# Embedding interaction tower: quarter matmuls for neighbouring stages, two swap buffers, weights at stage 12, a new order of folds and sums

**Trace summary.** The page is one execution under the profiler, slowest core; times in us unless marked ns, Lnnn a source line. Parts: engine busy times, 40 slices in busy tenths (PEclk is TensorE's granted clock), DMA queues, the critical chain, the costliest instruction groups (busy, mean ns, idle before and its releaser), DMA issues.

```text
span 239.4 us, 4038 instructions
## 1 busy us (share of the span) xinstructions
PE 219.4 (92%) x1148; PEld 88.5 (37%) x1148; DVE 165.4 (69%) x176; ACT 138.4 (58%) x1049; POOL 115.5 (48%) x122
## 2 busy tenths in 40 slices
PE   8899989999999999998889999998999982299995
PEld 3333333344424343424334443443342410043441
DVE  0899578677696988997958979999799970200100
ACT  0030010089984969583979699989999890000132
POOL 4777777777777772787657567711011110000000
PEclk9999999999999999999999999999999995579999
DMA  5894117231474641899999698989867999300000
GB/s 172 236 313 153 22 27 204 64 125 24 121 211 121 192 126 37 170 266 219 237 260 219 216 199 199 250 163 202 175 131 152 203 185 234 114 3 0 0 0 0
DMA packets 13161, 35.59 MB, mean 149 GB/s; under 512 B 4050, under 2 KB 4310, under 8 KB 11220
## 3 DMA queue, kind: packets, MB, share of 16 engines
q0 software_dynamic: 5344, 18.10, 37.1%
q1 hardware_dynamic: 6440, 15.58, 20.7%
q10 hardware_dynamic: 1356, 1.67, 2.5%
HBM read 16.45 MB, written 0.00 MB: 69 GB/s over the span
## 4 chain that ended last, share of the span: by engine, by line
PE 62%; DMA 16%; POOL 7%; issue 7%; DVE 4%; SPq 3%; ACT 1%; DVEq 0%
PE u_ps L818 19%; PE z_ps L848 10%; PE u_ps L773 9%; PE u_ps L571 7%; PE u_ps L804 7%; DMA gathered<-in_tbl,ids_sb 7%; POOL gathered L650 5%; DMA prod<-prod 4%; DMA b_sb<-in_b 3%; DVE prod L749 3%; PE t_ps L784 2%; PE u_ps L861 2%; DMA early<-in_hot_ids 2%; PE u_ps L814 2%; POOL prod L657 2%
## 5 line engine op out<-in xcount | busy, mean ns | idle before, releaser
L686 ACT ACTIVATE early<-early 128x64 f32<-128x64 f32 x512 | 122.5, 243 | 17.0 <-DVE early L749 15.2
L686 ACT ACTIVATION_READ_ACCUMULATOR early<-early 128x1 f32 x512 | 96.9, 189 | 0.0
L818 PE MATMUL u_ps<-factor,k_sb 64*128 64x512 f32 x160 | 79.9, 612 | 0.9 <-ACT factor L677 0.7
L819 PE MATMUL u_ps<-factor,k_sb 64*128 64x512 f32 x160 | 80.6, 616 | 0.0
L650 POOL DMA_INDIRECT gathered<-in_tbl,ids_sb x72 | 69.2, 961 | 21.9 <-issue 21.9
L749 DVE TENSOR_TENSOR prod<-u_ps,split 128x1024 f32<-128x1024 f32 x56 | 65.0, 1216 | 7.6 <-PE u_ps L819 7.6
L749 DVE TENSOR_TENSOR prod<-u_ps,factor 128x1024 f32<-128x1024 f32 x36 | 42.4, 1218 | 19.4 <-PE u_ps L816 9.1
L818 PEld LDWEIGHTS u_ps<-factor,k_sb 64*128 64x128 f32 x160 | 26.4, 185 | 45.4 <-issue 42.5
L749 DVE TENSOR_TENSOR early<-u_ps,quads 128x1024 f32<-128x1024 f32 x32 | 37.7, 1216 | 6.7 <-PE u_ps L804 6.7
L650 POOL DMA_INDIRECT quads<-in_tbl,ids_sb x32 | 33.0, 1032 | 12.0 <-issue 9.4
L657 POOL DMA_DIRECT2D prod<-prod x14 | 13.1, 937 | 44.2 <-DVE prod L749 44.0
(11 more groups left out here) (40 smaller groups left out, 110.4 us busy)
## 6 DMA issues: line engine op xcount, KB each, us to landing
prod<-prod POOLq DMA_DIRECT2D x14, 1024.0 KB, 9.2
k_sb<-in_kern SPq DMA_DIRECT2D x8, 768.0 KB, 7.5
split<-factor SPq DMA_DIRECT2D x48, 64.0 KB, 3.6
early<-in_hot_ids SPq DMA_DIRECT2D x6, 256.0 KB, 5.2
prod<-in_tbl ACTq DMA_DIRECT2D x6, 224.0 KB
gathered<-in_tbl,ids_sb POOLq DMA_INDIRECT x72, 4.5
swapped<-factor SPq DMA_DIRECT2D x8, 128.0 KB
w_sb<-in_w SPq DMA_DIRECT2D x1, 1024.0 KB, 10.8
```

The costliest lines, as they stand in the source:

```text
L686: last = act.activation(one, one, ACT.Copy, accum_out=batch_z[:, 2 * (w % 2) + t, z:z + 1])
L818: pe.matmul(u[:, 0, :], k[0:E, :], factor[0:E, J, :], start=True, stop=True)
L819: last = pe.matmul(u[:, 1, :], k[E:P, :], factor[E:P, J, :], start=True, stop=True)
```

**Timings so far.**

| What | Before |
|---|---|
| median of 3 runs | 240.93 us (240.04 to 243.8) |
| profiled execution, its own time | 241.18 us |
| span of the profile | 239.4 us |
| TensorE busy | 219.4 us, 92% |
| VectorE busy | 165.4 us, 69% |
| ScalarE busy | 138.4 us, 58% |
| GpSimd busy | 115.5 us, 48% |
| shares of the chain that ended last | TensorE 62%, DMA 16%, GpSimd 7% |

**Computes.**

```python
e = jnp.stack([tbl_f[ids[:, f]] for f in range(32)], axis=1)      # 512 x 32 x 64
p, q = e[:, row_idx, :], e[:, col_idx, :]                         # 496 pairs
z = jnp.einsum('bpe,fpe,bpf->bp', p, kernel, q)                   # 512 x 496
h = jnp.concatenate([z, dense_ctx], axis=1)                       # 512 x 512
h = jnp.maximum(h @ W_top1 + b_top1, 0.0)                         # 512 x 512
h = jnp.maximum(h @ W_top2 + b_top2, 0.0)                         # 512 x 256
y = h @ W_top3                                                    # 512 x 1
```

**Patch.** The first matmul of a "next" block, 64 rows by 128 columns, is split in two of 64 by 64. The tile for swapped fields has two halves used in turn, with a semaphore for each swap, and a swap waits for the block two swaps back. The transfers of the top layers' weights are issued with the moves of stage 12. In the planner, assumed durations change: a fold is ready for GpSimd 1.5 us later, and lands after 8.0 us instead of 6.0. A sum that begins a bank waits for the copy of the bank before. Each burst of sums has a limit, the open rounds spread evenly over the bursts that are left.

```diff
+WEIGHTS_AT = 12
-TURN_US, COPY_US = 0.6, 0.8
+TURN_US, COPY_US = 0.7, 0.8
-FOLD_US, FOLDED_US = 1.3, 6.0
+FOLD_US, FOLDED_US, FOLD_LATE_US = 1.25, 8.0, 1.5
...
-        pe = max(pe, ready[g]) + SUM_US
+        pe = max(pe, can_begin(g)) + SUM_US
         summed.append(g)
         if last_of_bank(g):
             steps.append(("bank", all_rounds[g].bank))
-            dve = max(dve, pe) + BANK_US
-
-    def add_sums(hold=0):
-        while len(pending) > hold and ready.get(pending[0], NEVER) <= pe:
+            dve = copied = max(dve, pe) + BANK_US
+
+    def can_begin(g):
+
+        return max(ready.get(g, NEVER), copied + SIGNAL_US if g and last_of_bank(g - 1) else 0)
+
+    def add_sums(hold, count):
+        while len(pending) > hold and count and can_begin(pending[0]) <= pe:
             add_sum()
+            count -= 1
...
-                folds.append((g, product[n]))
+                folds.append((g, product[n] + FOLD_LATE_US))
...
-            if pending and ready.get(pending[0], NEVER) <= pe:
+            if pending and can_begin(pending[0]) <= pe:
                 pe += SWITCH_US
-                add_sums()
+
+                add_sums(0, -(-(len(all_rounds) - len(summed)) * BURST_BLOCKS // (len(block) - n - 1)))
...
-        swapped = sb("swapped", [P, B])
+        swapped = sb("swapped", [P, 2, B])
...
-                if i:
-                    sp.wait_ge(u_ready, rests[i - 1] + 1)
-                sp.dma_start(swapped[0:E, :], factor[E:P, b, :]).then_inc(swapped_in, 16)
-                sp.dma_start(swapped[E:P, :], factor[0:E, a, :]).then_inc(swapped_in, 16)
+                if i >= 2:
+                    sp.wait_ge(u_ready, rests[i - 2] + 1)
+                sp.dma_start(swapped[0:E, i % 2, :], factor[E:P, b, :]).then_inc(swapped_in[i], 16)
+                sp.dma_start(swapped[E:P, i % 2, :], factor[0:E, a, :]).then_inc(swapped_in[i], 16)
...
+            moves.append((first_with(WEIGHTS_AT), "weights", 0))
             moves.sort()
...
             assert not moves
-            sp.dma_start(w1_sb[:, :, :], w1).then_inc(weights_in, 16)
-            sp.dma_start(w2_sb[:, :, :], w2).then_inc(weights_in, 16)
-            sp.dma_start(w3_sb[:, :], w3).then_inc(weights_in, 16)
-            sp.dma_start(b1_sb[:, :], b1).then_inc(weights_in, 16)
-            sp.dma_start(b2_sb[:, :], b2).then_inc(weights_in, 16)
...
                     elif kind == "next":
-                        pe.matmul(u[:, 0, :], k[0:E, :], factor[0:E, J, :], start=True, stop=True)
+                        pe.matmul(u[0:E, 0, :], k[0:E, 0:E], factor[0:E, J, :], start=True, stop=True)
+                        pe.matmul(u[E:P, 0, :], k[0:E, E:P], factor[0:E, J, :], start=True, stop=True)
                         pe.matmul(u[0:E, 1, :], k[E:P, 0:E], factor[E:P, m, :], start=True, stop=True)
                         last = pe.matmul(u[E:P, 1, :], k[E:P, E:P], factor[E:P, J, :], start=True, stop=True)
```

More of the change, by code:

```diff
@@ L255, in plan @@
     landed = {J: FIRST_HOT_US for J in HOT_STAGES}
-    turned, pe_turned, product, ready, folded, summed = {}, {}, {}, {}, {}, []
+    turned, pe_turned, product, ready, folded, summed, copied = {}, {}, {}, {}, {}, [], 0
     act_queue, batches, done, quarter, folds = [], 0, {}, 0, []
@@ L323, in add_sum @@
     def add_sum():
-        nonlocal pe, dve
+        nonlocal pe, dve, copied
         g = pending.pop(0)
@@ L332, in add_sum @@
             steps.append(("bank", all_rounds[g].bank))
-            dve = max(dve, pe) + BANK_US
-    def add_sums(hold=0):
-        while len(pending) > hold and ready.get(pending[0], NEVER) <= pe:
+            dve = copied = max(dve, pe) + BANK_US
[3 more added lines that the diff above has]
+        while len(pending) > hold and count and can_begin(pending[0]) <= pe:
             add_sum()
+            count -= 1
     def slot_free(n):
+        nonlocal pe
         if n not in round_at:
@@ L348, in slot_free @@
         if what == "sum":
+            if g not in summed:
+                pe += 2 * SWITCH_US
             while g not in summed:
@@ L361, in plan @@
                 lookup()
-            while len(pending) > 1 and max(pe, ready.get(pending[0], NEVER)) + SUM_US <= landed[todo[0]]:
+            while len(pending) > 1 and max(pe, can_begin(pending[0])) + SUM_US <= landed[todo[0]]:
                 add_sum()
@@ L365, in plan @@
             if block[n].J in turned:
-                add_sums(max(0, len(pending) - 1))
+                add_sums(max(0, len(pending) - 1), 1)
         free = slot_free(n)
@@ L479, in build @@
         hot_rows_in = sem("hot_rows_in")
-        swapped_in = sem("swapped_in")
+        swapped_in = [sem(f"swapped_in{i}") for i in range(len(RESTS))]
         split_in = [sem(f"split_in{i}") for i in range(len(FOLD_QUADS))]
@@ L602, in split_quad, with load_weights @@
                                      factor[first:first + E // 2, (a, b)[j // 2], :]).then_inc(split_in[i], 16)
+            def load_weights():
+                sp.dma_start(w1_sb[:, :, :], w1).then_inc(weights_in, 16)
+                sp.dma_start(w2_sb[:, :, :], w2).then_inc(weights_in, 16)
+                sp.dma_start(w3_sb[:, :], w3).then_inc(weights_in, 16)
+                sp.dma_start(b1_sb[:, :], b1).then_inc(weights_in, 16)
+                sp.dma_start(b2_sb[:, :], b2).then_inc(weights_in, 16)
             sp.dma_start(ids_sb[:, :, :], ids).then_inc(ids_in, 16)
@@ L621, in _ @@
                         swap_fields(i)
+                    elif what == "split":
+                        split_quad(i)
                     else:
-                        split_quad(i)
+                        load_weights()
                 if c < chunks:
@@ L806, in _ @@
                     elif kind == "rest":
-                        pe.wait_ge(swapped_in, 2 * 16 * (rests.index(n) + 1))
+                        i = rests.index(n)
+                        pe.wait_ge(swapped_in[i], 2 * 16)
                         a, b = RESTS[J][1]
-                        pe.matmul(u[0:E, 0, :], k[0:E, 0:E], swapped[0:E, :], start=True, stop=True)
-                        pe.matmul(u[E:P, 0, :], k[E:P, E:P], swapped[E:P, :], start=True, stop=True)
+                        pe.matmul(u[0:E, 0, :], k[0:E, 0:E], swapped[0:E, i % 2, :], start=True, stop=True)
+                        pe.matmul(u[E:P, 0, :], k[E:P, E:P], swapped[E:P, i % 2, :], start=True, stop=True)
                         pe.matmul(u[0:E, 1, :], k[E:P, 0:E], factor[E:P, b, :], start=True, stop=True)
```

**After the run.** New time over old: 0.9291, so faster.

| What | Before | After |
|---|---|---|
| median | 242.1 us (240.04 to 243.8, 4 runs) | 224.48 us (223.25 to 224.95, 4 runs) |
| ratio | | 0.9291, 95% interval 0.9198 to 0.9384 |
| span of the profile | 239.4 us | 223.1 us |
| TensorE busy | 219.4 us, 92% | 210.9 us, 95% |
| last two "rest" blocks, start of the first | 191.42 us | 189.10 us |

A second series with new runs of both kernels gave 225.51 against 241.21 us, ratio 0.9317 (0.9269 to 0.9366). Every ratio here is taken over the runs that lie within 1.5% of the fastest run of their kernel, every median over all runs.

What follows compares the result with a forecast made beforehand. TensorE was taken to bound the kernel, with the change acting hardest at its end. The terms 12.8 + 2.1 + 3 - 1.5 gave 16.4 us saved, so 224.5 us, between 219 and 231.

Steps and rivals of the forecast that it cites:

- The end: Last swapped matmuls and first top-layer matmuls on TensorE: waits and slow clock save 12.8 us, two late next blocks 2.1 us.
- the two waits and the slow clock: Near the end, 5.26 us for the field swap, 4.72 for weights, 0.96 and 1.83 of slow clock go: 12.8 us.
- two shorter blocks: The next blocks at 192.44 and 194.50 us, on the path, save 1.04 us each as quarters: 2.1 us.
- The wait for the weights: First top-layer matmuls wait 4.72 us for weights issued behind the swap; issuing them at stage 12 ends it.
- The weights' cost: 1.6 MB moved where DMA is busy 0.91: about 7 us of transfer, some 1.5 us reaching TensorE.
- case of no gain: Weights delay gathers and folds by 7 us, spread sums wait for folds, idle time lowers the clock: 238 us.
- The six other blocks of neighbouring stages: Next blocks before the last two: quarters save 6.2 us, half counted, 3 us, as VectorE, gathers and folds share the middle.
- The planner: GpSimd stands 44.0 us before folds; planning folds later should let lookups pass and hold the counted half; no term.

**Why the prediction was right in its total, and which of its steps were not.**

The forecast was 224.5 us between 219 and 231; measured were 224.48 and, in a second series, 225.51. That the first agrees to 0.02 us is luck: the forecast took its 16.4 us from 240.93, and the kernel before came out at 242.1 with one more run.

**Main cause.** TensorE in the kernel before stood still near the end because the transfer of two swapped fields waited for a block on TensorE to free its only buffer, and the weights of the top layers waited behind that swap in the same in-order queue. With the second swap buffer alone, everything else as before, the kernel took 230.76 instead of 241.58 us: 10.8 of the roughly 17 us that the whole change gained. The last swap then left at 160.0 us instead of 192.6, the weights at 162.9 instead of 194.1, and the waits of 5.26 and 4.72 us and the slow clock behind them were gone.

**The end: 12.8 us for the two waits and the slow clock plus 2.1 us for two shorter blocks, 14.9 us forecast.** From the third block with swapped fields to the end the kernel before took 47.98 us and the kernel after 34.00 with one more group of sums (0.99 us): 14.97 us less for the same work. The clock's share is read from rows: the sixteen matmuls that took 8.96 us took 7.13 without the idle time ahead of them.

**The wait for the weights, 4.72 us, to be ended by issuing them at stage 12: it ended, but this step was not needed.** In the kernel after the weights left at 118.8 us and TensorE did not wait for them. But the wait had come from the swap ahead of the weights, and the second buffer alone ends it: with the weights put back at the end of the queue and all else as after, the kernel took 221.00 us instead of 224.48, and no wait stood at its end. Moving them is a net loss.

**The weights' cost: 1.5 us forecast, 3.3 to 3.9 us measured.** This term was less than half of what it should have been. The 1.5 MB (1536 KB, the forecast's 1.6 MB) fell into a stretch, 118 to 145 us, in which the DMA share was 0.92 before and 1.02 after. Gathers landed in 8.8 instead of 5.2 us, TensorE waited 3.71 us for one of them, and then worked at the lower clock for a part of the next 15 us (mean 0.82). Around that stall the kernel after lost 6.2 us against the same kernel with the weights last; 2.15 of them it had gained before, mostly because the other had met the lower clock after a wait of 1.90 us, and 0.4 it made up later, which leaves 3.7 in the two profiles. The forecast's 1.5 us came from transfer time alone; the slow clock behind a wait, which it had counted at the end, it named for the middle only in its case of no gain. The Trainium skill says in DMA: Bandwidth & Descriptors, section "Issuing engines are not separate DMA queues", that transfers started by different engines run on the same 16 DMA engines and interleave. The landing times agree: with the weights issued by SyncE in that stretch, GpSimd's gathers landed 3.6 us later than in the kernel before, and its folds took 13.7 us instead of 8.4 in the same kernel with the weights last.

**The six other blocks of neighbouring stages: 3 us forecast.** With the quarter matmuls alone the third block with swapped fields started 1.5 us earlier (189.95 against 191.42) and the kernel took 2.5 us less. The reason given, that VectorE, gathers and folds share the middle, fits: TensorE's waits for folds rose from 1.7 to 2.7 us and for gathers from 1.9 to 2.6, and its mean granted clock from 120 to 150 us fell from 1.00 to 0.94. The two blocks near the end bring almost nothing alone (47.55 us from there to the end instead of 47.98), since the wait for the swap grows by 2.35 us; beside the second buffer the end forecast with them, 14.9 us, came out.

**The planner: no term forecast, 4.5 us measured alone.** This was the second term mis-sized. The forecast looked at GpSimd's 44.0 us before folds and expected lookups to get past. With the planner alone that wait total hardly moved (42.5), and the last lookup went out 3.3 us earlier without shortening TensorE's waits for gathers (1.8 us after 1.9). What the new order took away are TensorE's own waits for folds, 1.7 us to none, in a place that the forecast had not looked at. They are about half of the 3.2 us between the two profiles; where the rest of the 4.5 comes from stays open.

So the total owes part of its closeness to errors of opposite sign: the planner's gain was left out, and the weights were priced some 2 us too cheap. For the middle the forecast was 3 - 1.5 = 1.5 us, and the two profiles give 1.3; but behind that stand 5.0 us gained, as the kernel with the weights last shows, and 3.7 lost to the weights. Parts do not add up simply either. The three useful parts alone give 10.8 + 2.5 + 4.5 = 17.8 us, together 20.6. The 2.1 us of the two blocks near the end, which count only once the stall no longer sets the end, would be most of the difference; no run isolates it.

**Why quarters are so much shorter.** In the kernel before the full-width matmul of a next block, 64 rows by 128 columns, ran alone and the two 64x64 ones after it, 2.06 us in sum; as four 64x64 ones the block took 1.02 us, and 0.91 with another block of quarters behind it. The Trainium skill, TensorEngine Tiling (Array Packing), section "Tiling Modes", says that changing the tiling mode drains the engine, while different tiles can run matmuls in parallel. The trace agrees: two 64x128 matmuls on different row halves start 0.01 us apart, quarters too, but in a next block of the kernel before the two quarters start only where the full-width matmul ends (it starts at 192.44 us and they at 193.49), though they use the other half of the rows.

**What to carry to other kernels.**

When a transfer near the end is late, follow its queue backwards before moving it: the transfer ahead of it may wait for a buffer, and one more buffer there frees all that stands behind. A transfer moved into a busy stretch (here a DMA share of 0.92) costs its neighbours, and the TensorE wait that follows can cost clock as well: here 3.71 us of wait came to 6.2. Price both, and ask first whether the move is needed. Where a part of the change saves work just ahead of a wait with another cause, expect little from it until that cause is gone (here 0.4 of 2.1 us).

**What the runs showed of the hardware.**

As the profiler records them, matmuls do not start strictly in the order of the program once halves of the rows differ. The TensorE timeline of the kernel before with the planner alone changed, where a next block of the old form (L829 to L831) is followed by the last rest block, which is written as L824, L825, L826, L827:

```profile
193.01 1.12 PE L829 MATMUL u_ps<-factor,k_sb 64*128 64x512 f32 x2
194.06 0.64 PE L830 MATMUL u_ps<-factor,k_sb 64*64 64x512 f32 x1
194.07 0.64 PE L831 MATMUL u_ps<-factor,k_sb 64*64 64x512 f32 x1
194.08 0.64 PE L824 MATMUL u_ps<-swapped,k_sb 64*64 64x512 f32 x1
194.10 0.64 PE L827 MATMUL u_ps<-factor,k_sb 64*64 64x512 f32 x1
...
194.97 0.59 PE L826 MATMUL u_ps<-factor,k_sb 64*64 64x512 f32 x1
194.98 0.59 PE L825 MATMUL u_ps<-swapped,k_sb 64*64 64x512 f32 x1
```

L824 and L827 use rows 0 to 63 and start beside L830 and L831, which use rows 64 to 127; L825 stands ahead of L827 in the program but needs the busy half and starts 0.88 us after it. The kernel before shows the same order at 71.95 and 72.84 us. So part of a block of quarters hides behind the one before it.

TensorE's clock fell after waits in the middle of the kernel, but the length of the wait alone did not decide it. After waits of 1.76 us (planner alone, at 119.00 us), 1.90 us (weights last, at 117.24), 1.95 us (quarters alone, at 132.22), 2.53 us (second buffer alone, at 169.47) and 3.71 us (the kernel after, at 144.76) stretches at 1.2 GHz follow; the mean granted clock of the first is 0.66 from 119 to 124 us. After a wait of 1.71 us in the kernel after (at 116.77) and one of 2.58 us in its second profile (at 118.47) the granted clock stayed at 1.00.

A small swap seems to be slow beside a large fold. In the kernel before with the planner alone changed the two swap transfers were issued at 190.01 and 190.94 us, before a 1 MB fold at 191.41, and their block started at 194.08 without a wait. In the kernel before they were issued at 192.64 and 193.56, around a fold at 193.06, and the block could start only at 201.89; with the quarter matmuls alone, at 191.17 and 192.09 around a fold at 191.59, only at 200.37. In all three the weights were issued 0.55 us behind the second swap. The traces agree, but no run isolates the fold as the cause.
